# Two attentions, a feed-forward and a memory layer on one core: the last stage's turns laid among its products, and products without a reader where TensorE waits

**Profile.** One profiled execution on the slowest core, in us unless ns is written; L12 is line 12 of the kernel. 1 busy time (PEld: TensorE's weight loads), 2 busy tenths in 40 slices (PEclk: granted clock), 3 DMA queues, 4 the chain that ended last, 5 costly groups with the idle time before them and its releaser, 6 DMA issues.

```text
span 1033.2 us, 13279 instructions
## 1 busy us (share of the span) xinstructions
PE 927.4 (90%) x4710; PEld 633.7 (61%) x4710; DVE 533.1 (52%) x935; ACT 415.2 (40%) x812; POOL 178.6 (17%) x190
## 2 busy tenths in 40 slices
PE   6748997999999899999999889999999797989996
PEld 5637885555557543333433367888887686767775
DVE  4246446566624565688888352222233465344543
ACT  3343231455442134477777743122212343343331
POOL 2447332005221101400000021221102100000000
PEclk9969997899999865599999999999999999799999
DMA  9843387866540514233330050102020242010000
GB/s 325 301 141 109 116 245 186 201 171 159 140 109 2 133 42 133 63 85 88 73 77 3 2 184 1 54 1 92 1 92 1 93 138 83 1 42 11 21 21 31
DMA packets 90689, 97.37 MB, mean 94 GB/s; under 512 B 22888, under 2 KB 61620, under 8 KB 90612
## 3 DMA queue, kind: packets, MB, share of 16 engines
q1 hardware_dynamic: 88688, 93.74, 31.5%
q10 hardware_dynamic: 1796, 2.50, 0.7%
q0 software_dynamic: 128, 0.10, 0.0%
HBM read 70.76 MB, written 25.17 MB: 93 GB/s over the span
## 4 chain that ended last, share of the span: by engine, by line
PE 58%; DVE 8%; ACT 5%; issue 2%; POOL 0%; ACTq 0%; DVEq 0%; POOLq 0%
PE acc L918 7%; PE pair L646 6%; PE pair L647 6%; PE pair L648 6%; PE acc L646 6%; PE acc L647 5%; PE acc L648 5%; PE pair L892 4%; PE work L902 4%; ACT cprobs L1337 2%; PE acc L902 2%; PE work L930 1%; PE acc L815 1%; DVE row_max L1677 1%; DVE row_max L1805 1%
## 5 line engine op out<-in xcount | busy, mean ns | idle before, releaser
L1677 DVE TENSOR_REDUCE row_max<-pair 128x1 f32<-128x1024 f32 x128 | 153.7, 1221 | 49.3 <-PE pair L892 46.8
L1337 ACT ACTIVATE cprobs<-work 128x512 f32<-128x512 f32 x174 | 97.5, 598 | 45.0 <-PE work L902 44.1
L646 PE MATMUL pair<-actT_hi,ff_hi 128*128 128x512 f32 (+3 forms) x264 | 95.2, 361 | 4.6 <-issue 2.8
L647 PE MATMUL pair<-actT_lo,ff_hi 128*128 128x512 f32 (+3 forms) x264 | 94.7, 359 | 0.1
L648 PE MATMUL pair<-actT_hi,ff_lo 128*128 128x512 f32 (+3 forms) x264 | 94.5, 358 | 0.0
L918 PE MATMUL acc<-cprobs,v_cross 128*32 128x512 f32 x512 | 78.6, 690 | 0.1
L1398 ACT ACTIVATE silu_t<-pair 128x512 f32<-128x512 f32 (+3 forms) x33 | 17.3, 525 | 147.3 <-PE pair L648 147.1
L1302 ACT ACTIVATE probs<-pair 128x512 f32<-128x512 f32 (+3 forms) x128 | 49.4, 438 | 63.1 <-PE pair L803 59.7
L892 PE MATMUL pair<-k_cross,q_cross 48*128 48x512 f32 x256 | 70.2, 546 | 5.1 <-DVE row_max L1677 4.1
L902 PE MATMUL work<-q_cross,k_cross 50*128 50x512 f32 x174 | 68.2, 472 | 6.0 <-ACT cprobs L1337 4.8
L892 PEld LDWEIGHTS pair<-k_cross,q_cross 48*128 48x128 f32 x256 | 27.4, 211 | 74.7 <-issue 63.8
(11 more groups left out here) (332 smaller groups left out, 2078.3 us busy)
## 6 DMA issues: line engine op xcount, KB each, us to landing
q_self<-q_scr SPq DMA_DIRECT2D x48, 128.0 KB, 3.2
k_self<-k_scr SPq DMA_DIRECT2D x48, 128.0 KB, 3.3
cv_scr<-cv_tile SPq DMA_DIRECT2D x8, 512.0 KB, 8.9
v_scr<-v_tile SPq DMA_DIRECT2D x8, 512.0 KB, 3.6
v_self<-v_scr SPq DMA_DIRECT2D x16, 256.0 KB, 3.7
k_cross<-ck_scr SPq DMA_DIRECT2D x32, 128.0 KB, 2.7
v_cross<-cv_scr SPq DMA_DIRECT2D x16, 256.0 KB, 3.6
q_cross<-cq_scr SPq DMA_DIRECT2D x32, 128.0 KB, 3.6
```

The lines of the kernel that those rows point to most:

```text
L646: pe.matmul(acc, s_hi, m_hi, start=first, stop=False)
L647: pe.matmul(acc, s_hi, m_lo, start=False, stop=False)
L1337: free(act.activation(cross_prob(u, r, h), acc[:, :], ACT.Exp, scale=scale), ("cross", "T", u, r, h))
L1677: free(dve.tensor_reduce(row_max[:, u % 2, j, i:i + 1], acc[:, :, :].rearrange("p a b -> p (a b)"), AX, ALU.max, negate=True), product)
```

**Starting point.**

- median of 3 runs: 1031.38 us (1029.31 to 1034.16)
- profiled execution: 1035.07 us, span 1033.2 us
- mean granted clock of TensorE: 0.925
- busy, share of the span: PE 90%, PEld 61%, DVE 52%, ACT 40%, POOL 17%
- chain that ended last, by engine: PE 58%, DVE 8%, ACT 5%

**Reference program.**

```python
x = rms_norm(hidden_states, ln_in_w)
mixed = where(vm, x @ v_qkv, x @ l_qkv)                 # vm: the expert of each token
q, k, v = heads(split(mixed, 3)); q, k = apply_rotary(q, k, position_ids, l)
ctx = sdpa(q, k, v, causal=True)
h = hidden_states + where(vm, ctx @ v_dense, ctx @ l_dense)
cq = heads(rms_norm(h, ln_post_cross_w) @ cq_w); ck, cv = heads(split(encoder_outputs @ ckv_w, 2))
h = h + sdpa(cq, ck, cv, causal=False) @ cdense_w
mi = rms_norm(h, ln_post_attn_w)
h = h + where(vm, (silu(mi @ v_gate) * (mi @ v_up)) @ v_down, (silu(mi @ l_gate) * (mi @ l_up)) @ l_down)
# second layer
memory_proj = memory @ W_mem
attn = softmax(h @ memory_proj.T / sqrt(512))
memory_context = attn @ memory_proj
gate = sigmoid(concat(h, memory_context) @ W_gate + b_gate)
out = rms_norm(h + gate * memory_context, norm_w)
```

**Patch.** First part: the turns of the last stage lie among products. Four of the weights' turns come before the feed-forward's last two `down` products, and the other 18 turns one behind each of the first 18 of the 24 products `G` and `qm` (list `PREP`); the two weights' loads have a semaphore each, and the split of W_mem stands behind the four turns. One piece of a low-part copy on VectorE (`low_piece`) moves ahead of the feed-forward's other work for that block.

Second part: `keep_busy` issues matmuls of the turned activations into a bank that the next real product overwrites; nobody reads them. They stand at the wait for the q weights, at the start of self-attention, before and in the first steps of cross-attention, at its end, and before the last turns ahead of the feed-forward.

```diff
                 FF_ORDER.append(("block", q))
                 if c and q == blocks_of[cut][FF_CUTS[c - 1][0]]:
                     FF_ORDER += [("down", (FF_CUTS[c - 1], t)) for t in tiles_of[FF_CUTS[c - 1]]]
+                if cut == (1, 0, 0) and q == blocks_of[cut][0]:
+                    FF_ORDER.append(("piece", ((1, 1), 0)))
             if cut[0] == 1:
                 FF_ORDER.append(("others", cut[1]))
-        FF_ORDER += [("down", (FF_CUTS[-1], t)) for t in tiles_of[FF_CUTS[-1]]]
+
+
+        halves_at = KC + KH
+        for i, t in enumerate(tiles_of[FF_CUTS[-1]]):
+            FF_ORDER += [("wT", halves_at + 2 * i), ("wT", halves_at + 2 * i + 1), ("down", (FF_CUTS[-1], t))]
+        PREP_TURNS = [("hsT", t) for t in range(T)] + [("wT", g) for g in range(KC, halves_at)]
+        PREP_TURNS += [("mcT", (0, g)) for g in range(TB)] + [("wT", g) for g in range(KC)]
+        PREP_PRODUCTS = [("G", m, i) for m in range(KC) for i in range(KH)]
+        PREP_PRODUCTS += [("qm", (b, m), i) for b in range(B) for m in range(KC) for i in range(KH)]
+        PREP = []
+        for n, (what, u, i) in enumerate(PREP_PRODUCTS):
+            PREP.append((what, u, i))
+            PREP += [(*turn, 0) for turn in PREP_TURNS[n:n + 1]]
...
+        self_steps[1].append(("busy", 3, 0))
+        self_steps[2].insert(1, ("busy", 3, 0))
+        self_steps[3].insert(0, ("busy", 3, 0))
+        self_steps[3].append(("busy", 6, 0))
+        self_steps[8].append(("busy", 2, 0))
         cross_steps = cross_attention_steps()
         cross_steps[0] += [("norm", T - 1, 0)]
         cross_steps[1] += [("turn", T - 2, 0)]
         cross_steps[2] += [("turn_low", T - 2, 0), ("turn", T - 1, 0)]
         cross_steps[3] += [("turn_low", T - 1, 0)]
+
+        cross_steps[0].insert(0, ("busy", "turns", (0, 3)))
+        cross_steps[1].insert(-1, ("busy", "turns", (1, 2)))
+        cross_steps[2].append(("busy", "queries", 3))
+        cross_steps[3].append(("busy", "queries", 2))
+        for at in range(14, 17):
+            cross_steps[at].insert(1, ("busy", "values", 2))
...
+        def keep_busy(pe, acc, n, width=L):
+
+            for _ in range(n):
+                pe.matmul(acc[:, 0:width], actT_hi[:, 0, 0:P], actT_hi[:, 0, 0:width], start=True, stop=True)
+
...
+                if stage == "mlp" and t >= T - 3:
+                    acc = claim(pe, ("actT", stage, t), t % 2)
+                    keep_busy(pe, acc[:, :], 4)
+                    pe.wait_ge(xs_done, turn_no[(stage, t)] + 1)
+                else:
+                    pe.wait_ge(xs_done, turn_no[(stage, t)] + 1)
+                    acc = claim(pe, ("actT", stage, t), (H2, H3)[t % 2] if (stage, t) in LATE_TURNS else t % 2)
...
+                if m == 0:
+                    acc = claim(pe, ("rotT", c, t), (W0, W1)[m % 2])
+                    keep_busy(pe, acc, 8, 3 * P)
+                    pe.wait_ge(rotated, m + 1)
+                else:
+                    pe.wait_ge(rotated, m + 1)
+                    acc = claim(pe, ("rotT", c, t), (W0, W1)[m % 2])
...
+                if (c, t) == ("q", 0):
+                    wait_emptied(pe, ("kT", B * M // L - 1, 1))
+                    wait_emptied(pe, ("actT", "in", 2))
+                    keep_busy(pe, banks[A1], 36, 3 * P)
...
+                claim(pe, ("self", "T", 0, 0, 1), H2)
                 for todo in self_steps:
                     for what, u, r in todo:
+                        if what == "busy":
+                            keep_busy(pe, banks[H2][:, :], u)
+                            continue
...
+                        if m == 0:
+                            keep_busy(pe, banks[CQ_PLACES[b][m]], (14, 6)[b], (2 * P, L)[b])
...
+                        if what == "busy":
+                            if u == "turns":
+
+                                wait_emptied(pe, ("actT", "cross", T - 4 + r[0]))
+                                keep_busy(pe, banks[(W0, W1)[r[0]]][:, :], r[1])
+                            elif u == "queries":
+                                if ("cqT", 1, 0) not in filled_as:
+                                    claim(pe, ("cqT", 1, 0), CQ_PLACES[1][0])
+                                keep_busy(pe, banks[CQ_PLACES[1][0]][:, :], r)
+                            else:
+                                if ("cross", "PV", 0) not in filled_as:
+                                    claim(pe, ("cross", "PV", 0), A0)
+                                keep_busy(pe, banks[A0][:, :], r)
+                            continue
...
+                            if u == UNITS - 1:
+                                keep_busy(pe, acc[:, :], 4)
+                            wait_emptied(pe, ("cross", "PV", u))
...
+            def turn_weight(g):
+                if g == halves_at:
+                    pe.wait_ge(gate_w_in, 16)
+                product = ("wT", g)
+                acc = claim(pe, product, (W0, W1)[g % 2])
+                src, k = (wm_raw, g) if g < KC else (wg_raw, g - KC)
+                for d in range(KH):
+                    mm = pe.transpose(acc[:, d * P:(d + 1) * P], src[:, d, k * P:(k + 1) * P], ident[:, :])
+                fill_done(mm, product)
+
             for what, u in FF_ORDER:
                 if what == "block":
                     block_product(u)
                 elif what == "down":
                     down(*u)
-                else:
+                elif what == "wT":
+                    turn_weight(u)
+                elif what == "others":
                     with pe.If(vision[T] > 0):
                         others(u)
 
-            pe.wait_ge(lmem_in, 32)
-            for g in range(KC + 2 * KH):
-                product = ("wT", g)
-                acc = claim(pe, product, g % 2)
-                src, k = (wm_raw, g) if g < KC else (wg_raw, g - KC)
-                for d in range(KH):
...
+            for what, u, i in PREP:
+                if what == "wT":
+                    turn_weight(u)
+                elif what == "mcT":
+                    turn_context_pair(*u)
+                elif what == "hsT":
+                    wait_emptied(pe, ("down", 1 if u in LAST else 0, len(FS) - 1, u))
+                    acc = claim(pe, ("hsT", u), (W0, W1)[u % 2])
                     for k in range(KH):
-                        mm = three(pe, acc[:, 0, :], both(wm_hi, wm_lo, slice(None), k, slice(m * P, (m + 1) * P)),
...
+                elif what == "G":
+                    if u == 0:
+                        if i == 0:
+                            pe.wait_ge(lmem_in, 16)
+                            pe.wait_ge(wm_ready, 1)
+                            claim(pe, ("G", 0), A0)
+                        wait_emptied(pe, ("wT", halves_at + i))
+                    elif i == 0:
+                        claim(pe, ("G", u), A1)
+                    mm = three(pe, banks[(A0, A1)[u]][:, :], both(wm_hi, wm_lo, slice(None), i, slice(u * P, (u + 1) * P)),
+                               both(wgT_hi, wgT_lo, slice(None), KH + i, slice(None)), i == 0, i == KH - 1)
+                    if i == KH - 1:
+                        fill_done(mm, ("G", u))
+                else:
+                    b, m = u
+                    if i == 0:
+                        for t in range((b + 1) * TB - 2, (b + 1) * TB):
+                            wait_emptied(pe, ("hsT", t))
+                        claim(pe, ("qm", b, m), (PR0, PR1)[m])
+                    mm = three(pe, banks[(PR0, PR1)[m]][:, 0, :], both(wm_hi, wm_lo, slice(None), i, slice(m * P, (m + 1) * P)),
+                               both(actT_hi, actT_lo, slice(None), i, slice(b * L, (b + 1) * L)), i == 0, i == KH - 1)
+                    if i == KH - 1:
+                        fill_done(mm, ("qm", b, m))
 
             for n in range(T + 2):
                 if n < T:
                     b = n // TB
+                    if n == 0:
+                        for g in range(KC):
+                            wait_emptied(pe, ("wT", g))
...
+            act.wait_ge(lmem_in, 16)
             act.activation(wm_hi[:, :, :], wm_raw[:, :, :], ACT.Copy).then_inc(wm_hi_done, 1)
...
+            def low_piece(cut, i):
+                s = cut_at[cut][0]
+                hi, lo, raw = weight_pieces(cut)[i]
+                dve.wait_ge(high_copied[s], copy_before[cut] + i + 1)
+                dve.tensor_tensor(lo, raw, hi.bitcast(F32), ALU.subtract).then_inc(weights_ready[s], 1)
...
+                    weight_lo(q)
+                    if q == KC + 2 * KH - 1:
+                        dve.wait_ge(wm_hi_done, 1)
+                        dve.tensor_tensor(wm_lo[:, :, :], wm_raw[:, :, :], wm_hi[:, :, :].bitcast(F32), ALU.subtract)\
+                           .then_inc(wm_ready, 1)
...
-            sp.dma_start(wg_raw[:, :, :], rows(W_gate)).then_inc(lmem_in, 16)
+            sp.dma_start(wg_raw[:, :, :], rows(W_gate)).then_inc(gate_w_in, 16)
...
```

(118 more changed lines are left out.)

**Effect.** Change in run time: -3.4%.

The changed kernel takes 1000.43 us (median of 5, 992.5 to 1008.46), the kernel before beside it 1034.16 us; the ratio is 0.9658, 95% interval 0.9592 to 0.9724. A ratio is taken over the executions within 1.5% of the fastest of their kernel alone, and is not the quotient of the two medians beside it.

A forecast was written before the change was run, and what follows sets the result against it. TensorE was taken as the bound, waiting on copies in the last stage and slowed by its clock from the cross-attention's first units on. 14 + 20 + 8 - 7 = 35 us less gave 996 us, range 976 to 1020 us.

The forecast's parts named there:

- three gains and one charge: Whole kernel: gains of 14 us in the last stage, 20 and 8 us from the clock, less 7 us for added products.
- The turns among the products: Last stage: 22 turns laid among products no longer wait for their copies; 14 us less, some wait for weights staying.
- The clock behind the passage: Cross-attention from its first units: if added products hold the clock, 194 matmuls take 194/312 of 54 us, 20 us less.
- This condition: Cross-attention: that products without readers at the passage hold the clock through the 54 us behind it, for 20 us.
- The passage and the starts: Low-clock stretches just before the cross-attention's 54 us and at the self-attention's start: some 8 us less, an estimate.
- The charge for the added products: All places of added products: 22 us of work, mostly where TensorE waits anyway, so 7 us charged.
- The feared way to slower: Added products: clock not held, half rate, 44 us, perhaps 15 us in waits; 1046 us in all, slower given 0.05.
- the clock term: Cross-attention behind the passage: 20 us less if the added products hold the clock through the 54 us.

The follow-up runs named there:

- the second comparison: The unaltered changed kernel, timed again beside the follow-up experiments against the kernel before: 995.94 us against 1025.52 us, ratio 0.9717.

**Why the prediction was right, and where it was not.**

The forecast was 996 us, 35 us less than before, by three gains and one charge; 1000.43 us was measured, 34 us less, and 30 us less in the second comparison. Two things made the kernel faster. With the turns laid among the products, and the moved piece of VectorE's copy, but without the added products, the kernel took 1012.24 us against 1025.52 us before: 13 us less. With the products that nobody reads as well it took 995.94 us, 16 us less again, because TensorE spent less time at half clock (57 us against 117 us, by the medians). Executions of one kernel differ by 12 to 16 us here, so the split is rough: by the ratios of the same runs (0.9799 and 0.9717) it is 21 and 8 us.

**The turns among the products (forecast 14 us): right.** Between the start of the feed-forward's last gate or up product and of the first score of the memory layer lay 50.2 us before and 35.5 us in each of seven traces of kernels with the new order, with or without the added products: 14.7 us. Before, the chain went through a copy of 0.61 us on ScalarE and one of 0.70 us on VectorE for every two turns (there are two banks); now a product covers them, and the turns cost only their 0.44 us on TensorE. Part of the 14.7 us is clock: the turns stood alone at 0.50 for some 12 us, and now run at 1.00.

**What was left out.** The piece of VectorE's copy that was moved ahead was given no term. The span from the feed-forward's first gate product to its last such product was 235.9 us before and 231.4 to 233.3 us in the traces after, about 3 us less; no run took this part back alone.

**The clock behind the passage (forecast 20 us): right in kind, too large.** The forecast read the 54 us at 0.50 as one fall with the passage to the cross-attention, so that products holding the clock there would hold it further on. This condition is the step that failed. In the kernel before, the clock was back at 1.00 from about 369 to 376 us, and it fell anew behind a wait of 1.45 us for a max reduction (columns of the rows: length, busy and count of PE, PEld, DVE, ACT and POOL, then PEclk, DMA, GB/s):

```profile
372.00:378.00 6.00, 4.08 (x19) 1.95 (x20) 5.65 (x6) 3.07 (x6) 0.00 (x0) 0.89 0.50 141
378.00:384.00 6.00, 6.00 (x21) 2.15 (x21) 4.20 (x6) 3.42 (x8) 0.00 (x0) 0.50 0.09 34
```

The added products do hold the clock at the passage, in every trace: it took 22.4 to 23.6 us at 0.62 to 0.70 in three traces without them, 18.7 to 19.2 us at 1.00 in five with them. Behind it the clock still fell, and how long it then stayed low was not the same for the same program: the rest of the cross-attention took 226.00 us at 0.86 in one execution of the changed kernel, 209.10 us at 0.96 in another, against 224.30 us at 0.86 in the kernel before and 217.80 and 220.70 us in the two traces without these products. Without the products at the cross-attention the kernel took 1009.12 us, with them 995.94 us: 13 us by the medians and 9 us by the ratios, of which the passage is about 4 us. So some 5 to 9 us came where 20 us were forecast. What the products bring is fewer and shorter low stretches on the average. By the mean clock of each execution, (1 - clock) / 0.5 x span is the time at half clock: on the same chip its median was 125 us before, 117 us (98 to 147) without any added products, 101 us (82 to 112) without the cross-attention's, and 57 us (50 to 76) with all.

**The passage and the starts (forecast 8 us): about right.** The low stretches just before the 54 us are the passage, with its 4 us. At the wait for the q weights the added products took the idle time: TensorE's waits (us in total, times, longest), first in the kernel before, then in the changed one, read

```profile
PE acc L646 <- DVE w_lo_q L1573: 8.4, 1, 8.4
```

```profile
PE acc L674 <- DVE w_lo_q L1666: 0.8, 1, 0.8
```

The weights came no sooner by that; but TensorE then went on at full clock, and the self-attention's first scores came at 160.3 to 163.7 us in the six traces with these products, at 164.9 and 167.1 us without: about 4 us sooner on the average, which with the passage makes the 8. The forecast had put this part at the start of the self-attention; it came ahead of it. The self-attention itself gained little (133.9 to 135.3 us against 135.1 and 137.2 us).

**The charge for the added products (7 us)** wasn't measured by itself; it is in the net 16 us. The feared way to slower, that the clock isn't held and they only cost, is refuted by this gain.

**The sum.** That the gain came out within 2 us of the forecast in the first comparison is in part luck: the clock term was too large, and the moved piece, without a term, made up for some 3 us of it.

**The clock behind a wait.** At its third unit the cross-attention waits about 2 us for 8 KB of max rows that a 2.3 MB load of weights holds up. With ten products without a reader laid over this wait the clock stayed at 1.00 there, and moving the load by one unit moved wait and fall by one unit: so such a wait can take the clock down. It does not do so each time. In the trace without the cross-attention's added products TensorE waited 1.92 us for the same rows, and the clock stayed at 1.00 for the 6 us up to the next wait. Right behind the passage a wait of 1.2 us for max reductions was followed by 7 to 20 us at 0.50 in four of the five traces with all added products; in the fifth the clock stayed at 1.00. Nor are waits the only cause. In three of the eight traces, the one with the ten products among them, the clock also fell near the stage's end, where no wait was longer than about half a microsecond, and in the others the same instructions stayed at 1.00. What decides this, and how long a low stretch lasts, stays open.

**What to carry to other kernels.**

Where turns wait for two copies each and products stand right behind, lay the turns among the products; the gain can be read off the chain (here 14.7 us), and it came the same in every trace. Where TensorE's granted clock drops at a passage and the stage behind it is bound by TensorE, products that nobody reads, put where it waits anyway, are worth trying; reckon their worth for the passage alone, and count the rest by several executions, because the low stretch behind the next wait can be 10 us or 50 us. Before adding more, look at what ends the next wait.

**What the runs showed of the hardware.**

- The granted clock has two levels here, 1.00 and 0.50 (2.4 and 1.2 GHz), and stayed at 0.50 while TensorE was busy nearly all the time: from 384 to 438 us in the kernel before, with 52.45 of the 54 us busy. Of the 194 matmuls there 176 use 48 or 50 rows or 32 columns of the array. In the next 54 us, with 51.20 us busy, it was 1.00. The Trainium skill's page "TensorE: Matmul & The Clock Gate", Part 1, names the same two levels, and the rows agree.
- In the kernel before, the turns alone began at 1.00, and from about 875 us on they stood at 0.50 while TensorE was busy for 9.06 of 12 us:

```profile
876.00:888.00 12.00, 9.06 (x38) 6.96 (x37) 7.34 (x11) 6.65 (x11) 0.00 (x0) 0.50 0.01 1
888.00:900.00 12.00, 12.00 (x52) 9.78 (x51) 3.00 (x5) 2.39 (x4) 0.00 (x0) 0.97 0.00 0
```

With the first products the clock rose, and with products among the turns it stayed at 1.00 for the 26.50 us. The same page of the Trainium skill, Part 4 ("PE-mode transpose"), says that a transpose doesn't count as busy in the way a product does; the traces fit it, though TensorE also had gaps there, and no run parts the two.
- A microsecond at half clock cost less than half a microsecond: by a line through nine executions of the changed kernel the span grows by 0.37 us for each microsecond at half clock (from 990.5 us at clock 0.975 to 1006.6 us at 0.954). The same line gives about 973 us for this kernel at full clock throughout, an estimate.
- With a load of 2.3 MB on another queue under way, 8 KB landed 6.6 and 7.8 us after their issue.
